# A causal mask moved from GpSimd to TensorE, and extra matmuls between TensorE's waits, at the end of an attention layer

### What does this kernel compute?

```python
def _L0_attn_ref(x, Wq, Wk, Wv):            # 16 heads of size 8 on the first 128 channels
    ...
    wei = jnp.einsum('bhtd,bhsd->bhts', q, k) * scale
    causal = jnp.tril(jnp.ones((Tx, Tx), dtype=bool))
    wei = jnp.where(causal, wei, jnp.asarray(-jnp.inf, wei.dtype))
    wei = jax.nn.softmax(wei, axis=-1)
    out = jnp.einsum('bhts,bhsd->bhtd', wei, v)
    ...
def _L0_ffn_ref(x, router_w, router_b, expert_w, expert_b):
    ...
    logits = xf @ router_w + router_b
    S = jax.nn.softmax(logits, axis=-1)
    G, idx = jax.lax.top_k(S.T, k)           # k = 128 tokens of 2048 for each of 16 experts
    ...
x = L0_attn_x
x = _layernorm(x + _L0_attn_ref(x, L0_attn_Wq, L0_attn_Wk, L0_attn_Wv), axis=-1)
x = _layernorm(x + _L0_ffn_ref(x, L0_ffn_router_w, ...), axis=-1)
...
```

### Which lines change?

For the last sequence only, each of the 12 banks of second scores gets one more matmul ahead of the others, which adds -1e30 above the diagonal of the key tile that needs it; GpSimd's four cuts of that sequence are gone, and the matmuls with the values wait for the exponentials instead, each parity for its own. And TensorE gets 17 matmuls of 512 columns in bf16, in groups of two to four, between its work on the last two sequences; they write `bbank0`, which is not read any more.

```diff
--- before.py
+++ after.py
@@ -379,10 +379,6 @@
                     cut(s - 1, 1, 0, 2)
             scales(LATE)
             cut(LATE + 1, 1, 2, 6)
-            cut(LATE + 2, 0, 0, 2)
-            cut(LATE + 2, 0, 2, 6)
-            cut(LATE + 2, 1, 0, 2)
-            cut(LATE + 2, 1, 2, 6)
             add_attn(LATE + 1)
             scales(LATE + 1)
             add_attn(LATE + 2)
@@ -725,15 +721,23 @@
                     pe.wait_ge(nm_rows, 32 * (b + 1))
                 at_least(pe, b_exp, n - 2)
                 w, t0, s0 = (P, P, P) if c < 2 else (T, 0, 0)
+                masked = b == NB - 1
+                if masked:
+                    pe.matmul(bank[:, :].rearrange("p (h t) -> p h t", t=w)[:, :, 0:P], causal[:, 0, :],
+                              ident_b[:, :].unsqueeze(1).to_broadcast([P, len(pairs), P]), start=True, stop=False,
+                              skip_group_check=True)
                 for j, pair in enumerate(pairs):
                     mm = pe.matmul(bank[:, j * w:(j + 1) * w], kT[:, b % 2, pair, s0:s0 + P],
-                                   qT[:, b % 2, par, pair, t0:T], start=True, stop=True)
+                                   qT[:, b % 2, par, pair, t0:T], start=not masked, stop=True, skip_group_check=masked)
                 mm.then_inc(b_ps, 1)
 
             def values(b, u, par):
 
+                if b == NB - 1:
+                    pe.wait_ge(b_exp, 12 * b + 6 * u + 5 + par)
+                elif par == 0:
+                    pe.wait_ge(b_cut, 4 * b + 2 * u + 2)
                 if par == 0:
-                    pe.wait_ge(b_cut, 4 * b + 2 * u + 2)
                     at_least(pe, o_sb, 2 * b + u)
                 for j in range(4):
                     h = 8 * u + 2 * j + par
@@ -879,14 +883,26 @@
             values(LATE + 2, 0, 0)
             scores_b(LATE + 2, 11)
             values(LATE + 2, 0, 1)
+            def keep_warm(n):
+
+                for _ in range(n):
+                    pe.matmul(bbank[0][:, :].rearrange("p (h s) -> p h s", h=4), ident_b[:, :], causal[:, :, :],
+                              start=True, stop=True)
+
             for par in range(2):
                 values(LATE + 2, 1, par)
-            for t in range(TT):
-                o_T(LATE + 2, t)
+            keep_warm(2)
+            o_T(LATE + 2, 0)
+            o_T(LATE + 2, 1)
+            keep_warm(3)
             x_T(LATE + 1)
+            keep_warm(2)
             logits(LATE + 1)
+            keep_warm(4)
             x_T(LATE + 2)
+            keep_warm(2)
             logits(LATE + 2)
+            keep_warm(4)
 
 
 def rest_of_layers(nc, m, out):
```

### What did one profiled run look like?

The page is one execution under the profiler, slowest core; times in us unless marked ns, Lnnn a source line. Parts: engine busy times, 40 slices in busy tenths (PEclk is TensorE's granted clock), DMA queues, the critical chain, the costliest instruction groups (busy, mean ns, idle before and its releaser), DMA issues. The chain is left out here.

```text
span 487.5 us, 8407 instructions
## 1 busy us (share of the span) xinstructions
PE 395.2 (81%) x2879; PEld 310.7 (64%) x2879; DVE 372.6 (76%) x1169; ACT 207.0 (42%) x444; POOL 168.8 (35%) x277
## 2 busy tenths in 40 slices
PE   3566788988978967667189487999999999999991
PEld 1344556656656734545067467888888888888881
DVE  1588889999999835488756977778879779778775
ACT  2214557666765757367034264242223333233221
POOL 8700314323332344187212322122234334334332
PEclk9989999999999989597559887599999999999997
DMA  6920000000000000000000000000001001001001
GB/s 203 280 75 3 2 3 4 1 3 4 1 5 1 3 3 1 1 1 2 0 0 0 2 0 0 1 1 2 0 2 44 0 1 44 1 0 45 2 1 43
DMA packets 10474, 9.61 MB, mean 20 GB/s; under 512 B 1984, under 2 KB 9408, under 8 KB 10432
## 3 DMA queue, kind: packets, MB, share of 16 engines
q1 hardware_dynamic: 10432, 9.08, 6.2%
HBM read 6.79 MB, written 2.10 MB: 18 GB/s over the span
## 5 line engine op out<-in xcount | busy, mean ns | idle before, releaser
L1132 POOL TENSOR_TENSOR act_lo<-act_in,act_hi 128x256 fp32r<-128x256 f32 x72 | 51.8, 741 | 101.9 <-ACT act_hi L1222 52.0
L543 DVE TENSOR_REDUCE mx<-abank 128x2 f32<-128x512 f32 (+1 forms) x96 | 65.4, 686 | 5.4 <-PE abank L715 3.6
L348 POOL TENSOR_SCALAR_AFFINE_SELECT probs<-probs 128x1024 f32<-128x1024 f32 x32 | 35.3, 1104 | 92.2 <-ACT probs L429 92.2
L429 ACT ACTIVATE probs<-bbank 128x512 f32<-128x512 f32 x96 | 56.6, 606 | 21.5 <-PE bbank L729 21.4
L1530 PE MATMUL mm<-hT_hi,w_hi 128*128 128x512 f32 x144 | 59.3, 412 | 0.0
L1530 PE MATMUL mm<-hT_lo,w_hi 128*128 128x512 f32 x144 | 58.5, 406 | 0.0
L1530 PE MATMUL mm<-hT_hi,w_lo 128*128 128x512 f32 x144 | 58.1, 404 | 0.0
L1458 DVE SCALAR_TENSOR_TENSOR x<-dn,w,x 128x256 f32<-128x256 f32 x128 | 53.1, 477 | 1.1 <-PE dn L1530 0.9
L1439 DVE SCALAR_TENSOR_TENSOR half<-half,mm 128x512 f32<-128x512 f32 x36 | 24.7, 686 | 29.9 <-ACT half L1226 29.8
L1222 ACT CAST act_hi<-act_in 128x512 fp32r<-128x512 f32 x36 | 22.3, 621 | 47.8 <-DVE act_in L1443 47.8
L712 PE MATMUL abank<-causal,ident_b 128*128 128x256 bf16 (+1 forms) x96 | 31.2, 325 | 14.1 <-DVE mx L543 7.9
(11 more groups left out here) (238 smaller groups left out, 937.0 us busy)
## 6 DMA issues: line engine op xcount, KB each, us to landing
x<-in_L_attn_x SPq DMA_DIRECT2D x8, 256.0 KB, 4.5
out<-x SPq DMA_DIRECT2D x8, 256.0 KB, 2.3
w<-in_L_ffn_w_down SPq DMA_DIRECT2D x1, 1024.0 KB, 10.3
w_nat<-in_L_attn_W SPq DMA_DIRECT2D x1, 512.0 KB, 6.1
e0w<-in_L_ffn_expert_w SPq DMA_DIRECT2D x1, 256.0 KB, 5.1
qT<-nmT SPq DMA_DIRECT2D x16, 12.0 KB
e0b<-in_L_ffn_expert_b SPq DMA_DIRECT2D x1, 128.0 KB, 5.9
w<-in_L_ffn_sw_gate SPq DMA_DIRECT2D x1, 128.0 KB, 3.7
```

The lines of the kernel that those rows point to most:

```text
L348: pool.affine_select(out=part, in_=part, compare_op=ALU.is_ge, fill=0.0, base=0, pattern=[[0, 8], [1, P]], channel_multiplier=-1).then_inc ...
L429: act.activation(probs[:, u, k % 6, :], bbank[n % 3][:, :], ACT.Exp, scale=SCALE).then_inc(b_exp, 1)
L543: dve.tensor_reduce(mx[:, t, par, pairs[0]:pairs[-1] + 1], abank[n % 2][:, :].rearrange("p (h s) -> p h s", h=len(pairs)), AX.X, ALU.max). ...
L1132: pool.tensor_tensor(act_lo[:, i % 2, at].bitcast(F32R), act_in[:, i % 2, at], act_hi[:, i % 2, at], ALU.subtract).then_inc(lo_ok, 1)
```

### How long did it take before?

| | |
|---|---|
| time, median of 3 runs | 486.69 us (486.42 to 486.80) |
| the profiled execution's own time | 489.26 us |
| its span in the trace | 487.5 us |
| TensorE matmul busy | 395.2 us (81%) |
| VectorE busy | 372.6 us (76%) |
| ScalarE busy | 207.0 us (42%) |
| GpSimd busy | 168.8 us (35%) |
| mean granted TensorE clock | 0.907 |

### What did the forecast say?

A serial chain from scores to router softmax, 178 to 203 us, was taken to bound the change: mask 1.5 us later, cut 0.3 saved, clock 1.6 back, sum 0.4 us less, 486.3 us; range 485.2 to 487.4.

### What happened to the run time?

New time over old: 1.0044, so close to no change.

| | before | after |
|---|---|---|
| median, 20 runs each | 486.38 us (484.53 to 489.19) | 488.48 us (486.74 to 490.86) |
| ratio after / before | | 1.0044 (95%: 1.0028 to 1.0059) |
| the profiled execution's own time | 489.26 us | 486.75 us |

The change made the kernel 2.1 us slower. The two profiles say the opposite, 2.5 us faster. Both kernels scatter over 4 to 5 us, the profile of before is of an execution near its upper end and the one after near its lower end, so neither may be read as its kernel's usual execution.

The account below looks back on a forecast made before the run.

Parts of the forecast that it names:

- The mask puts off the last values by 1.2 us, 1.5 for its matmuls less 0.3 for the last cut: End of attention: mask matmuls on nearly full TensorE end the exponentials 1.5 us later; the missing cut saves about 0.3.
- the last cut: Before the last values: the cut goes, but they still wait for obank's copy out, so only about 0.3 us is saved.
- The fillers hold the clock and give 1.6 us back: Drain after attention: full clock returns 0.5, 0.8 and 0.5 us, 1.8 in all; held for most, about 1.6 us.
- the way that the prediction named for the other side: Drain: fillers too sparse, clock falls anyway, the mask's 1.2 us stays with a little filler delay, 488.0 us; slower given 0.15.
- A gain or loss at the end of attention reaches the end of the kernel as it is: Stages after attention: unsaid; the net 0.4 us saved at 178 to 203 us was taken whole into the kernel's time.
- the 0.5 us expected from the next stage: First transposes and rounds of the next stage: an estimated 0.5 us back at full clock, part of the 1.8.
- The profile stands for the kernel: Drain: unsaid; the clock of 0.58 at 195 to 200 us, read from the profile, was used to price the fillers.

Follow-up runs that it names:

- run 20: Not a run's label but a count: the kernel before, unchanged, executed 20 times; median 486.38 us (484.53 to 489.19).

### Why was the prediction wrong?

Forecast were 486.3 us, no measurable difference, in a range of 485.2 to 487.4; measured were 488.48 us against 486.38, ratio 1.0044 (1.0028 to 1.0059). **The main cause is the mask's matmuls, on a TensorE that had no free time there: in all six traces with them the end of attention came about 1.0 us later, and the mask alone made the kernel 2.4 us slower (ratio 1.0049, 1.0025 to 1.0073; measured again 1.0054, 1.0030 to 1.0079). The fillers (the extra matmuls that nothing reads), which were to pay for it, brought nothing that can be measured by themselves (1.0004, 0.9974 to 1.0033).** Beside the mask they may give a little back: the whole change measured 1.0031 to 1.0044 in four measurements, the mask alone 1.0049 and 1.0054, but the intervals overlap.

- *The mask puts off the last values by 1.2 us, 1.5 for its matmuls less 0.3 for the last cut.* Right, if a little large. From 180 to 185 us, in the middle of the mask's matmuls, TensorE was busy for all 5.00 us (4.94 before). From the transposed maxima of the last sequence to its last exponential it took 14.69 us in the trace after instead of 13.34, 1.35 more, and to its last values 16.24 instead of 15.15, 1.1 more. To the transposes of its output it took 17.5 to 17.7 us in the four traces with neither mask nor delay and 18.5 to 18.6 us in six with the mask. GpSimd's cut was not worth much, as was said: behind it stood the copy out of the one output bank, and the last values wait for that copy now. What the prediction left out is that the delay also carries the last transposes behind a fall of the clock: with the mask alone the step from the last output's transposes to the search took 11.66 us in both traces, 0.45 more than in the two later ones of before, so up to there the mask alone costs 1.4 us.

- *The fillers hold the clock and give 1.6 us back.* This step failed. The price was read from a single trace, one in which the clock fell at 195.8 us and both last steps on the path ran at 1.2 GHz. Against that trace the gain up to the search (the next stage's hunt for the 128th largest probability of each expert) is 1.3 us, as priced: 10.37 us from the last output's transposes to the search instead of 11.66. But in two other traces of the kernel before the clock fell at 199.2 and at 197.8 us, and the same step took 11.2 us, so there the gain is 0.85 us, against a mask of 1.0. And it isn't had every time: in one of four traces of the changed kernel the clock fell at 198.6 us all the same, the step took 11.76 us, and the search started 1.5 us later than in the same two traces of before. So the way that the prediction named for the other side, the clock falls anyway and the mask stays, with 488.0 us, is part of what happens. That its time lies near the measured one is in part chance, since in the other three traces the clock held up to the search.

- *A gain or loss at the end of attention reaches the end of the kernel as it is.* This stood in the sum unsaid, and single executions don't bear it out. From the search to the first expert of the second layer it took 111.2 to 114.8 us in three traces of the same kernel before, by where the clock fell and rose. With the fillers alone the clock stayed up from 181.9 to 233.1 us, and the linear part of the second layer began 1.3 us earlier, counted from the transposed maxima, than in two traces of before. That includes the 0.5 us expected from the next stage. But the clock, down again by then, came back 4.6 us after that start instead of 3.4 to 3.5, and at the first expert 0.4 us of the gain were left. Whether a loss grows on the way in the average is not shown. A delay of 0.96 us on ScalarE, without any matmul, made the kernel 2.0 us slower (1.0041, 1.0016 to 1.0065): a delay alone is enough for a loss like this one, but the interval, 0.8 to 3.2 us, still holds the delay's own size. Its trace has a late rise of the clock (253.8 us), and so has one trace of before without any delay.

- *The profile stands for the kernel.* The profiled execution of before had taken 489.26 us where the median was 486.69. That was in the table of the profile, and it warned that the stretches at the low clock might be more than the usual. The fall at 195.8 us should have been priced as one case of several.

Two executions of the changed kernel that run alike to within 0.1 us up to 285 us have the clock falling at 295.6 us in the one and 298.8 us in the other, and end 2.76 us apart. The Trainium skill says on its page "TensorE: Matmul & The Clock Gate", in the section "What's actually happening", that the look at activity by which TensorE's clock is gated runs free and does not start anew with a kernel, so that the point of the change varies from run to run. The two executions agree with it in what they can show.

What stays open: where most of the 2.1 us is lost. In the four traces of the changed kernel the search starts 28.9 to 30.4 us after the transposed maxima, in three of before 28.9 to 29.1, which is 0.4 us more in the mean; the other 1.7 us lie outside this stretch. From the search to the first expert the mean is the same in these traces (112.5 and 112.4 us), and the traced executions themselves differ by only 1.0 us in the mean; four and three traces are too few to find the rest.

### What carries over to other kernels?

Moving work to an engine because another one is slow at it pays only where the receiving engine has free time in that very stretch: look at its busy time there, and at what else ends the wait that is to go (here a copy out of a bank 0.4 us before the cut). Fillers against a falling clock are worth what the clock costs in the usual execution, not in the one that was profiled, and only if the stages behind don't lose again what they save; compare the profiled execution's own time with the median first, and take a second trace if it is off by more than the effect. Where the clock changes later in the kernel, measure a small delay by itself: it tells what a microsecond at that point is worth, given enough runs (here 12 left an interval of 0.8 to 3.2 us).

### What did the hardware show that was not expected?

The kernel before, run 20 times, took 484.53 to 489.19 us on one core without any change. In its three traces most of the spread (3.6 of 4.75 us) comes from the 110 us after the search starts; from the first expert to the last addition eight of eleven traces of all kernels agree within 0.1 us (159.52 to 159.62), one is at 159.67, and two that had more of the low clock there are at 161.05 and 161.11. At the start of the linear part the clock came back 3.4 to 6.2 us after TensorE had begun to work without a gap, in eleven traces, and an earlier start did not always meet an earlier rise. And a filler is not free at the low clock: four of them took 1.87 us instead of 1.02, which in one trace carried TensorE's queue to within 0.3 us of the next stage's start.
